# Staggering the two graphs of a pair by half a half turn, with the attention mask written into PSUM by ScalarE

## The chip, the cores and the metric

The kernel runs on 1 core of one Trainium2 chip. The metric is the time in device microseconds of one execution. Before the change it is 1511.86 us, the median of 3 runs (1510.89 to 1518.85). TensorE is PE in the profile, VectorE DVE, ScalarE ACT, GpSimd POOL, and SyncE, which here issues every DMA, SP (its queue is SPq).

## The reference

32 graphs of 256 nodes with 256 features each, and a 256 x 256 adjacency per graph, go through five layers. All five are masked attention over the nodes, a residual sum and a layer normalisation:

```python
def attention_layer(x, adj, ...):            # layers 0 and 4: one head of width 256
    sc = jnp.einsum('bld,bmd->blm', x @ Wq, x @ Wk) * scale
    sc = jnp.where(adj == 0, -jnp.inf, sc)
    w = jax.nn.softmax(sc, axis=-1)
    y = x + jnp.einsum('blm,bmd->bld', w, x @ Wv) @ Wo + bo
    return layer_norm(y, gamma, beta)
# layer 1: the same with 8 heads of width 32 (q, k, v with biases)
# layers 2, 3: one head, q and k of width 128 with biases, scores / sqrt(128),
#              the attention acts on x itself, then @ Wc.T, residual, layer norm
```

The result is the x of all 32 graphs after layer 4.

## The kernel before

**Tiling.** A tile has 128 partitions, so that a graph's 256 x 256 matrix is two chunks (`C = 2`) side by side, 128 x 512 elements. Products that need fp32 accuracy are split into a high and a low part and cost three matmuls (lines 519 to 521). Each graph in work owns two PSUM banks, `bank[s][0]` and `bank[s][1]`; four graphs (slots `s`) are in work, so all eight banks are used.

**Steps.** A layer of a graph is a fixed sequence of steps. `turn` transposes x on PE; `project` and `values` multiply it with prepared weights; `score` adds the mask and the scores in bank 1; ACT takes exp (`score` on ACT), PE transposes the probabilities (`probs`), `attend` multiplies them with the values, and DVE and POOL do the normalisation (`stats`, `mean`, `norm`, `residual`). The mask is a bf16 tile of 0 and -1e30; PE adds it by a matmul with an identity, 512 columns wide (line 588 in `score`, line 636 in `head_score`), and this is the first matmul of the accumulation.

**Layer 1** has eight rounds per graph. In round r, `head_score` on PE waits until ACT has read the scores of round r - 1 out of bank 0, then multiplies the mask and the head's scores into it; DVE finds the row maximum (line 956); ACT takes exp twice into two precisions (lines 725 and 727, two instructions each); POOL forms the low part (line 1059); SP transposes it by a DMA (`flip`, line 443); PE multiplies it with the head's values into bank 1 (`head_output`, lines 653 and 654), and DVE sums three parts of it (line 962). The operands of `head_score` come from four `stack` DMAs for every two heads (line 435). After the eighth head DVE makes the denominators (lines 971 and 976) and POOL multiplies (line 1050).

**Order.** The graphs go in pairs, 16 of them. A half turn runs the young pair through layer 0 and the heads of layer 1, and beside it the old pair through the end of layer 1 and layers 2 to 4. The order on each engine is written out by hand: a table for every engine lists graph, step and layer (or head), for the first half turn, for a middle one, which is repeated, and for the last. In these tables `y` is the young and `o` the old pair, and the digit behind it the seat of the graph in its pair. Seats 0 and 1 of a pair do the same step nearly side by side; so both graphs' heads lie in the same stretch. All engines run in order and wait on semaphores.

Of the kernel before, what the change touches and what calls it, by code (L numbers as in the profile page):

```python
# [13 lines left out]
PAIR = 2  # L14
# [4 lines left out]
FIRST = 1  # L19

# [45 lines left out]
YOUNG, OLD = "young", "old"  # L66


def steps_of(table):

    rows = [row.split() for row in table.replace("\n", ",").split(",") if row.strip()]
    return [(YOUNG if who[0] == "y" else OLD, int(who[1]), step, int(n)) for who, step, n in rows]
# [13 lines left out]
"""),
    "DVE": steps_of("""
y0 values 0, y1 mask 0, y0 prep 0, y0 turn 0, y0 mask 0, y1 turn 0, y0 prep 1, y0 project 0, y0 prep 2
y1 project 0, y0 score 0, y0 split 0, y0 prep 3, y0 probs 0, y0 inverse 0, y1 score 0, y1 split 0, y0 attend 0
y0 stats 0, y0 mean 0, y1 probs 0, y0 norm 0, y1 inverse 0, y1 attend 0, y0 turn 1, y1 stats 0, y1 mean 0  # L90
y1 norm 0, y0 project 1, y1 values 0, y1 turn 1, y0 prep 4, y1 project 1, y0 head_score 0, y0 values 1
y1 values 1, y0 prep 5, y0 head_score 1, y1 head_score 0, y0 prep 6, y0 head_score 2, y1 head_score 1, y0 prep 7
y1 head_score 2, y1 head_output 0, y0 head_output 0, y0 head_score 3, y0 head_output 1, y1 head_score 3
y0 prep 8, y1 head_output 1, y0 head_score 4, y1 head_score 4, y0 prep 9, y0 head_output 2, y1 values 2
y1 head_output 2, y0 head_score 5, y1 head_score 5, y1 head_output 3, y0 prep 10, y0 head_output 3
y1 head_score 6, y0 head_score 6, y0 prep 11, y0 values 2, y1 head_output 4, y1 head_score 7, y1 head_output 5
y0 head_output 4, y0 head_score 7, y0 head_output 5, y0 prep 12, y1 head_output 6, y0 head_output 6
y1 head_output 7, y0 head_output 7, y0 probs 1
"""),
    "ACT": steps_of("""  # L100
y0 turn 0, y1 turn 0, y0 project 0, y1 project 0, y0 values 0, y0 score 0, y1 values 0, y0 probs 0, y1 score 0
y1 probs 0, y0 turn 1, y0 project 1, y1 turn 1, y1 project 1, y0 values 1, y0 head_exp 0, y1 values 1
y0 head_exp 1, y1 head_exp 0, y1 head_exp 1, y0 head_exp 2, y1 head_exp 2, y0 head_exp 3, y1 head_exp 3
y1 head_exp 4, y0 head_exp 4, y1 head_exp 5, y0 head_exp 5, y1 head_exp 6, y0 head_exp 6, y1 head_exp 7
y0 head_exp 7, y1 probs 1
"""),
# [998 lines left out]
```

## Time and profile before

| | before |
|---|---|
| median of 3 runs | 1511.86 us |
| the profiled execution's own time | 1509.76 us |
| its span, first to last instruction | 1508.0 us |
| PE, DVE, ACT, POOL busy | 1362.1, 1264.7, 914.4, 970.8 us |
| granted TensorE clock, mean | 0.975 |
| matmuls that lay the mask | 32 x 12 = 384 |

The page shows shares over the whole span, and the work is a repeated half turn between a beginning and an end, so the half turn is what to look at: DVE makes the mask of a pair's first graph at the same point of each one, and the distance of two such instructions is one half turn. A matmul's busy time overlaps that of the next; what one costs is read from the distance of two starts.

### The profile page before, as it was taken

Reading aid. Unit: us, or ns where it says so; the run is one execution under the profiler, and the core shown is the slowest. Engines: PE = TensorE matmul, PEld = TensorE weight load, DVE = VectorE, ACT = ScalarE, POOL = GpSimd, SP = SyncE. Lnnn points to the kernel's source line nnn. Section 1 sums busy time; section 2 is a strip of 40 time slices with the busy share of each in tenths; the row PEclk is TensorE's granted clock in tenths of the full one; section 3 lists DMA queues with packets and bytes.
Section 4 is the critical chain, followed back from the end, with each engine's and each line's share of the span. In section 5 each row is a group of like instructions: output and inputs, shape, how many; then the busy total and the mean of one; then the engine's idle time right before and its main releaser. Section 6 shows DMA issues by size and latency. Waiting matters only on the chain.

```text
span 1508.0 us, 32561 instructions
## 1 busy us (share of the span) xinstructions
PE 1362.1 (90%) x11345; PEld 1275.5 (85%) x11488; DVE 1264.7 (84%) x3283; ACT 914.4 (61%) x2369; POOL 970.8 (64%) x935
## 2 busy tenths in 40 slices
PE   7779899998989899898999989999898999999875
PEld 7559898988989898897988879898897989889765
DVE  6678898888889888888888888898888888888855
ACT  2436848575584757658475664847567484756732
POOL 1445767766676676667666766767677666667743
PEclk8879999999999999999999999999999999999998
DMA  4853909366390835639184572927447292753800
GB/s 137 185 116 74 179 30 187 66 144 116 86 175 29 178 76 132 128 78 180 31 168 83 116 140 56 186 54 151 95 116 145 58 185 54 150 96 85 147 14 15
DMA packets 339841, 167.45 MB, mean 111 GB/s; under 512 B 280672, under 2 KB 311008, under 8 KB 339680
## 3 DMA queue, kind: packets, MB, share of 16 engines
q1 hardware_dynamic: 339680, 165.37, 53.5%
q8 instruction: 93, 1.52, 0.4%
q14 instruction: 68, 0.56, 0.1%
HBM read 22.69 MB, written 8.39 MB: 21 GB/s over the span
## 4 chain that ended last, share of the span: by engine, by line
PE 50%; SPq 17%; ACT 10%; DMA 7%; POOL 6%; DVE 5%; issue 4%; POOLq 0%; DVEq 0%; ACTq 0%
PE bank L519 12%; PE bank L521 11%; PE bank L520 11%; SPq L435 11%; SPq L443 6%; DMA p_t<-p 4%; PE bank L624 4%; ACT p L725 4%; DMA stack<-parts 3%; PE bank L555 3%; PE bank L596 3%; PE bank L610 2%; ACT xt L727 2%; POOL xres L1022 2%; POOL y L1050 2%
## 5 line engine op out<-in xcount | busy, mean ns | idle before, releaser
L1065 POOL TENSOR_TENSOR rstd<-var_eps,half 128x2 f32<-128x2 f32 x160 | 113.4, 709 | 253.2 <-DVE var_eps L943 246.4
L725 ACT ACTIVATE p<-bank,head_max 128x256 f16<-128x256 f32 x512 | 220.6, 498 | 87.1 <-DVE head_max L956 70.2
L1022 POOL TENSOR_TENSOR xres<-y,row_g 128x512 f32<-128x512 f32 x160 | 205.9, 1287 | 41.7 <-DVE y L949 38.6
L1059 POOL TENSOR_TENSOR p<-xt,p 128x512 f16<-128x512 f32 x128 | 148.9, 1164 | 109.0 <-ACT xt L727 63.3
L1024 POOL TENSOR_TENSOR xres<-xres,row_b 128x512 f32<-128x512 f32 x160 | 209.1, 1307 | 12.6
L956 DVE TENSOR_REDUCE head_max<-bank 128x2 f32<-128x512 f32 x256 | 175.2, 685 | 38.6 <-PE bank L638 37.0
L1059 POOL TENSOR_TENSOR p<-prob,p 128x512 f16<-128x512 f32 x128 | 148.1, 1164 | 65.8 <-PE bank L654 50.8
L949 DVE TENSOR_SCALAR y<-bank,mean_var,rstd 128x256 f32<-128x256 f32 x320 | 157.0, 536 | 7.6 <-POOL rstd L1065 7.6
L519 PE MATMUL bank<-v,xt_hi 128*128 128x256 f32 x512 | 154.5, 302 | 8.1 <-DVE xt_lo L900 8.1
L519 PE MATMUL bank<-xt_hi,wh_qk 128*128 128x256 f32 x512 | 153.6, 300 | 8.2 <-DVE xt_lo L844 8.2
L638 PE MATMUL bank<-stack 128*128 128x256 f32 x512 | 148.8, 380 | 11.9 <-DMA stack<-parts 11.9
L707 ACT ACTIVATE prob<-bank,neg_max 128x256 f32<-128x256 f32 x256 | 120.1, 482 | 57.4 <-DVE neg_max L886 56.7
L521 PE MATMUL bank<-v,xt_lo 128*128 128x256 f32 x512 | 147.4, 288 | 0.0
L520 PE MATMUL bank<-g_hi,xt_hi 128*128 128x256 f32 x512 | 147.2, 287 | 0.0
L668 ACT ACTIVATE xt_hi<-bank 128x512 fp32r<-128x512 f32 x160 | 96.5, 615 | 83.0 <-PE bank L555 81.0
L653 PE MATMUL bank<-v_parts,p_t 128*128 128x99 bf16 x1024 | 112.1, 213 | 37.9 <-DMA p_t<-p 30.8
L520 PE MATMUL bank<-xt_lo,wh_qk 128*128 128x256 f32 x512 | 144.9, 283 | 0.0
L521 PE MATMUL bank<-xt_hi,wl_qk 128*128 128x256 f32 x512 | 144.8, 283 | 0.0
L924 DVE SCALAR_TENSOR_TENSOR bank<-bank,row_scale,xres 128x256 f32<-128x256 f32 x256 | 112.5, 485 | 31.4 <-PE bank L521 17.3
L653 PEld LDWEIGHTS bank<-v_parts,p_t 128*128 128x128 f16 x1024 | 84.8, 100 | 54.6 <-DMA p_t<-p 41.8
L844 DVE TENSOR_TENSOR xt_lo<-bank,xt_hi 128x512 fp32r<-128x512 f32 x160 | 109.6, 685 | 25.3 <-ACT xt_hi L668 24.6
L932 DVE BATCH_NORM_STATS2 stats<-bank 128x6 f32<-128x256 f32 x320 | 121.1, 420 | 4.0
(164 smaller groups left out, 4838.3 us busy)
## 6 DMA issues: line engine op xcount, KB each, us to landing
stack<-parts SPq DMA_DIRECT2D x512, 128.0 KB, 2.5
xin<-in_x SPq DMA_DIRECT2D x32, 256.0 KB, 3.1
adj_sb<-in_adj SPq DMA_DIRECT2D x32, 256.0 KB, 3.4
out<-xres SPq DMA_DIRECT2D x32, 256.0 KB, 2.1
p_t<-p SPq DMA_TRANSPOSE x256, 3.3
xt<-in_weights SPq DMA_DIRECT2D x8, 256.0 KB, 3.1
prob<-in_weights SPq DMA_DIRECT2D x7, 256.0 KB, 3.9
row_g<-in_rows SPq DMA_DIRECT2D x5, 128.0 KB, 2.9
```

Of the source, the lines that this page charges most:

```text
L435: sp.dma_start(stack[s][32 * part:32 * part + 32, q % 2].bitcast(F32), parts[s][32 * q:32 * q + 32, first:first + step + 1:step].bitcast(F ...
L519: pe.matmul(dst, l_hi, r_hi, start=first, stop=False)
L520: pe.matmul(dst, l_hi, r_lo, start=False, stop=False)
L521: return pe.matmul(dst, l_lo, r_hi, start=False, stop=last)
L638: mm = pe.matmul(dst[:, c, :], stack[s][:, q % 2, 0, r % 2, c * P:(c + 1) * P], stack[s][:, q % 2, 1, r % 2, :], start=False, stop=(c == C ...
L653: pe.matmul(dst[:, c, :], p16_t[s][:, r % 2, c, 0, k, :], right, start=(k == 0), stop=False)
L725: act.activation(p16[s][:, r % 2, c, 0, :], two(s, 0)[:, c, :], ACT.Exp, bias=head_max[s][:, r, c:c + 1])
L949: a = dve.tensor_scalar(y[s][:, c, :], two(s, 1)[:, c, :], mean_var[s][:, c, 0:1], rstd[s][:, c:c + 1], ALU.subtract, ALU.mult)
L956: dve.tensor_reduce(head_max[s][:, r, :], two(s, 0), axis=AX.X, op=ALU.max, negate=True).then_inc(head_maxed[s], 1)
L1022: pool.tensor_tensor(xres[s][:, :, :], y[s][:, :, :], wide(f"g{l - 1}"), ALU.mult).then_inc(scaled[s], 1)
L1024: pool.tensor_tensor(xres[s][:, :, :], xres[s][:, :, :], wide(f"b{l - 1}"), ALU.add).then_inc(res_made[s], 1)
L1059: pool.tensor_tensor(p16[s][:, r % 2, :, 1, :], p32[s][r % 2][:, :, :], p16[s][:, r % 2, :, 0, :], ALU.subtract).then_inc(head_lo[s], 1)
```

## The change

The diff has four parts.

1. **Stagger.** The pair's second graph (seat 1) runs half a half turn later than the first. The middle table now has three ages: `y` (this pair), `o` (the one before) and `z` (the one before that). In one period PE does, for seat 0, `y0` layers 0 and 1 and `o0` layers 1 to 4 as before; seat 1 is shifted: `o1` does its heads in the first half and layer 2 in the second, `z1` does layers 3 and 4 in the first half, and `y1` starts in the second.
2. **Own orders at both ends.** The first table now covers the work up to the third pair (`a` and `b` are the first two pairs), the last one the last three pairs (`u`, `v`, `w`). The middle one is repeated 13 times.
3. **Mask by ScalarE.** For rounds 1 to 7 of a graph's heads and for layers 2 and 3 (`LAID`), ACT copies the mask tile into the PSUM bank (`lay` and `relay`), and the matmuls add to it. Round 0 and layers 0 and 4 keep the mask matmul. So 7 + 2 of the 12 mask matmuls of a graph go, and 9 ACT copies of 128x512 come, 288 of each in all.
4. **Heads in pairs.** The outputs of two heads stand side by side in bank 1, and DVE sums them with one instruction of twice the size: 128 in place of 256. The denominators take one instruction in place of two.

```diff
+LAID = (2, 3)
-YOUNG, OLD = "young", "old"
+AGES = {"y": 0, "o": 1, "z": 2}
+ENDS = {"a": 0, "b": 1, "u": -3, "v": -2, "w": -1}
...
 ORDERS = {
     "PE": steps_of("""
-y0 turn 0, y1 turn 0, o1 probs 1, o0 probs 1, o1 attend 1, o0 attend 1, y0 project 0, y0 values 0, y1 project 0
...
+y0 turn 0, o1 head_score 0, o0 probs 1, z1 turn 3, o0 attend 1, z1 project 3, o1 head_score 1, z1 values 3
...
+def all_turns(turns, steps, first, order, last):
+    pairs = 2 * turns
+    for row in first:
+        do(steps, *row)
+    for h in range(2, pairs - 1):
+        for age, *row in order:
+            do(steps, h - age, *row)
+    for pair, *row in last:
+        do(steps, pairs + pair, *row)
...
             def score(s, i, l):
                 dst = two(s, 1)
-                pe.wait_ge(g_made[s], i * len(ONE_HEAD) + ONE_HEAD.index(l) + 1)
...
+                over = l in LAID
+                if over:
+                    pe.wait_ge(laid[s], i * len(LAID) + LAID.index(l) + 1)
+                else:
...
             def head_score(s, i, r):
-                if r >= 1:
-                    pe.wait_ge(head_exp[s], u * HEADS + r)
-                pe.matmul(bank[s][0][:, :], identb[:, :], mask[s][:, :, :].rearrange("p c n -> p (c n)"), start=True, stop=False)
+                if r == 0:
+                    pe.matmul(bank[s][0][:, :], identb[:, :], mask[s][:, :, :].rearrange("p c n -> p (c n)"), start=True, stop=False)
+                else:
+                    pe.wait_ge(mask_laid[s], u * (HEADS - 1) + r)
...
             def head_output(s, i, r):
-                u, dst = use(s, i), by_part(s)
+                u, dst = use(s, i), outputs(s)
...
-                else:
-                    pe.wait_ge(head_read[s], u * HEADS + r)
+                elif r % 2 == 0:
+                    pe.wait_ge(head_read[s], u * (HEADS // 2) + r // 2)
...
+            def relay(s, i, l):
+                if l not in LAID:
+                    return
+                act.wait_ge(g_made[s], i * len(ONE_HEAD) + ONE_HEAD.index(l) + 1)
...
+                act.activation(two(s, 1), mask[s][:, :, :], ACT.Copy).then_inc(laid[s], 1)
...
+            def lay_mask(s, i, r):
+                act.wait_ge(head_exp[s], use(s, i) * HEADS + r + 1)
+                act.activation(two(s, 0), mask[s][:, :, :], ACT.Copy).then_inc(mask_laid[s], 1)
...
             def head_output(s, i, r):
+                if r % 2 == 0:
+                    return
                 dve.wait_ge(head_done[s], use(s, i) * HEADS + r + 1)
...
-                dve.tensor_reduce(head_out[s][:, :, head_of(r), :], src, axis=AX.X, op=ALU.add).then_inc(head_read[s], 1)
+                dve.tensor_reduce(head_out[s][:, r // 2, :, :], src, axis=AX.X, op=ALU.add).then_inc(head_read[s], 1)
```

SP's queue in the middle of the program, before, where a half turn's heads begin: `stack0` and `p16_t0` belong to the graph of seat 0, `stack1` and `p16_t1` to that of seat 1.

```order
L435 DMA stack0<-parts0 32x2x512 x2
L435 DMA stack0<-parts0 32x1024
L435 DMA stack0<-parts0 32x2x512
L435 DMA stack1<-parts1 32x2x512 x2
L435 DMA stack1<-parts1 32x1024
L435 DMA stack1<-parts1 32x2x512
```

The same place after, for seat 1 (line 541 is the `stack`, line 549 the `flip` of the changed file):

```order
L549 DMA_TRANSPOSE p16_t0<-p160 128x8x128 x5
L541 DMA stack1<-parts1 32x2x512 x2
L541 DMA stack1<-parts1 32x1024
L541 DMA stack1<-parts1 32x2x512 x3
L541 DMA stack1<-parts1 32x1024
L541 DMA stack1<-parts1 32x2x512
L549 DMA_TRANSPOSE p16_t1<-p161 128x8x128
```

Before, the stacks of both graphs alternate at the head of the queue and the transposes of both follow mixed; after, one graph's stacks come when the other graph's transposes are nearly all issued.

ACT among the heads, before: `p160`, `prob0` and `xt0` are written for seat 0 of the young pair, `p161` and `prob1` for seat 1, and the other rows are steps of the old pair.

```order
L725 ACTIVATE p160<-bank00,head_max0 128x256 x2
L727 ACTIVATE prob0<-bank00,head_max0 128x256 x2
L690 ACTIVATE prob2<-bank21,col 128x256 x2
L725 ACTIVATE p161<-bank10,head_max1 128x256 x2
L727 ACTIVATE prob1<-bank10,head_max1 128x256 x2
L702 ACTIVATE v2<-bank20 128x512
L725 ACTIVATE p160<-bank00,head_max0 128x256 x2
L727 ACTIVATE xt0<-bank00,head_max0 128x256 x2
```

And after, among the heads of a seat 0 (lines 850 and 852 are the two exps, line 858 is `lay`):

```order
L850 ACTIVATE p160<-bank20,head_max0 128x256 x2
L852 ACTIVATE prob2<-bank20,head_max0 128x256 x2
L830 ACTIVATE xt1<-bank10 128x512
L858 ACTIVATE bank20<-mask2 128x512
L818 ACTIVATE v3<-bank30 128x512
L823 ACTIVATE prob3,total3<-bank31,neg_max3 128x256 x2
L850 ACTIVATE p160<-bank20,head_max0 128x256 x2
L852 ACTIVATE xt2<-bank20,head_max0 128x256 x2
```

Only one graph's rounds stand here now, and each has the copy of the mask between two rounds' exps, at times with a step of another graph in front of it.

## Rows read from the trace of the kernel before

**Rows 1.** The page: span, and the DMA engines' busy share in 40 slices, in tenths
```profile
span 1508.0 us, 32561 instructions
...
DMA  4853909366390835639184572927447292753800
```

**Rows 2.** Busy time in 13 half turns, a stretch without heads, one with heads
```profile
core 0: us, PE busy (x) PEld busy (x) DVE busy (x) ACT busy (x) POOL busy (x), PEclk, DMA share, GB/s
195.00:1347.20 1152.20, 1072.70 (x9138) 1011.53 (x9254) 998.21 (x2602) 740.13 (x1924) 787.89 (x756) 0.99 0.56 114
...
633.60:669.90 36.30, 36.18 (x283) 35.48 (x285) 33.02 (x91) 17.60 (x46) 22.25 (x21) 1.00 0.15 42
669.90:717.90 48.00, 42.03 (x394) 38.45 (x399) 40.29 (x98) 38.13 (x102) 34.70 (x36) 1.00 1.00 178
```

**Rows 3.** SP's queue in that stretch: start, us, issues
```profile
666.47 10.52 SPq L435 DMA_DIRECT2D stack<-parts  x16
...
708.41 6.66 SPq L443 DMA_TRANSPOSE p_t<-p  x4
```

**Rows 4.** The longest wait of PE's weight load, whole span: total, times, longest
```profile
PEld bank L653 <- DMA p_t<-p: 41.8, 50, 3.6
```

**Rows 5.** PE's timeline at two head scores: start, us, instruction
```profile
1385.94 0.28 PE L521 MATMUL bank<-xt_hi,wl_qk 128*128 128x256 f32 x1
1386.06 0.39 PE L636 MATMUL bank<-mask,identb 128*128 128x512 bf16 x1
1386.10 0.58 PE L638 MATMUL bank<-stack 128*128 128x256 f32 x2
1386.53 0.39 PE L636 MATMUL bank<-mask,identb 128*128 128x512 bf16 x1
```

**Rows 6.** Groups by line: busy us, mean ns of one
```profile
L956 DVE TENSOR_REDUCE head_max<-bank 128x2 f32<-128x512 f32 x256 | 175.2, 685 | 38.6 <-PE bank L638 37.0
...
L668 ACT ACTIVATE xt_hi<-bank 128x512 fp32r<-128x512 f32 x160 | 96.5, 615 | 83.0 <-PE bank L555 81.0
...
L962 DVE TENSOR_REDUCE head_out<-bank 128x66 f32<-128x198 f32 x256 | 87.3, 352 | 15.2 <-PE bank L654 14.1 <-DVE col L833 0.2 <-DVE v_row L826 0.2
```

**Rows 7.** DVE's timeline: head maxima 0, 1 and 7 of one graph of seat 0
```profile
1383.38 0.69 DVE L956 TENSOR_REDUCE head_max<-bank 128x2 f32<-128x512 f32 x1
...
1387.69 0.68 DVE L956 TENSOR_REDUCE head_max<-bank 128x2 f32<-128x512 f32 x1
...
1420.91 0.68 DVE L956 TENSOR_REDUCE head_max<-bank 128x2 f32<-128x512 f32 x1
```

**Rows 8.** ACT's timeline, the exps behind the first of these
```profile
1384.11 0.84 ACT L725 ACTIVATE p<-bank,head_max 128x256 f16<-128x256 f32 x2 [0.58 <-DVE head_max L956]
1384.84 0.84 ACT L727 ACTIVATE prob<-bank,head_max 128x256 f32<-128x256 f32 x2
```

**Rows 9.** DVE's timeline: first head maximum of all, masks of pairs 2 and 15
```profile
46.53 0.69 DVE L956 TENSOR_REDUCE head_max<-bank 128x2 f32<-128x512 f32 x1 [0.36 <-PE bank L638]
...
195.01 0.41 DVE L851 TENSOR_SCALAR mask<-adj_sb 128x512 bf16<-128x512 int32 x1
...
1347.16 0.42 DVE L851 TENSOR_SCALAR mask<-adj_sb 128x512 bf16<-128x512 int32 x1
```

**Rows 10.** DVE's timeline at the end: layers 2 and 3 of seat 0, last normalisation
```profile
1440.53 0.69 DVE L844 TENSOR_TENSOR xt_lo<-bank,xt_hi 128x512 fp32r<-128x512 f32 x1 [0.23 <-ACT xt_hi L668]
...
1460.53 0.67 DVE L844 TENSOR_TENSOR xt_lo<-bank,xt_hi 128x512 fp32r<-128x512 f32 x1
...
1501.66 0.99 DVE L949 TENSOR_SCALAR y<-bank,mean_var,rstd 128x256 f32<-128x256 f32 x2 [0.81 <-POOL rstd L1065]
```

**Rows 11.** The end again: granted clock in a window, and PE's timeline
```profile
1490.00:1500.00 10.00, 6.20 (x41) 5.50 (x41) 7.04 (x20) 2.61 (x7) 3.21 (x3) 0.85 0.00 1
...
1497.11 0.41 PE L519 MATMUL bank<-v,xt_hi 128*128 128x256 f32 x1
1497.32 0.41 PE L520 MATMUL bank<-g_hi,xt_hi 128*128 128x256 f32 x1
```

More of the change, by code:

```diff
@@ L89 @@
[L89 to L93, printed above, removed]
@@ L102 @@
[L102 to L106, printed above, removed]
-    "POOL": steps_of("""
-y0 values 0, y0 residual 0, y1 values 0, y0 mean 0, y1 residual 0, y1 mean 0, y0 values 1, y1 values 1
-y0 head_exp 0, y0 head_exp 1, y1 head_exp 0, y1 head_exp 1, y1 head_output 0, y0 residual 1, y0 head_output 0
@@ new lines @@
+b0 head_output 5, a0 project 4, a1 project 2, a1 values 2, a1 score 2, a0 score 4, a1 probs 2, a0 values 4
+a1 attend 2, b0 head_output 6, a0 probs 4, b1 values 1, b0 head_output 7, a0 attend 4
+""", ENDS),
+    "DVE": steps_of("""
+a0 mask 0, a0 prep 0, a0 turn 0, a1 mask 0, a0 prep 1, a1 turn 0, a0 project 0, a0 prep 2, a0 values 0
+a0 score 0, a0 split 0, a0 prep 3, a0 probs 0, a0 inverse 0, a1 project 0, a0 prep 4, a0 attend 0, a0 stats 0
+a1 score 0, a0 mean 0, a1 values 0, a0 prep 5, a0 norm 0, a0 prep 6, a0 turn 1, a0 prep 7, a1 split 0
@@ new lines @@
+y1 attend 0, y0 head_output 2, y0 head_score 5, o1 turn 2, o0 values 4, y0 head_output 3, o1 project 2
+y0 head_score 6, o1 values 2, o1 score 2, y1 turn 1, o0 score 4, y0 head_score 7, y0 head_output 4
+y0 head_output 5, o1 probs 2, y1 project 1, o1 attend 2, o0 probs 4, y0 head_output 6, y1 values 1
+y0 head_output 7, o0 attend 4
+""", AGES),
+    "DVE": steps_of("""
+y0 turn 0, o0 attend 1, o0 stats 1, o1 head_score 1, z0 norm 4, o0 mean 1, y0 mask 0, z1 score 3, o0 norm 1
+z1 split 3, y0 project 0, o1 head_score 2, o0 turn 2, z1 probs 3, z1 inverse 3, y0 score 0, y0 split 0
@@ L186 @@
+""", AGES),
 }
@@ L226, in head_of, with do @@
     return r // 2 + 4 * (r % 2)
-def half_turn(order, steps, young, old):
-    for who, seat, step, n in order:
-        if step not in steps:
-            continue
-        at = young if who == YOUNG else old
-        if at is not None:
-            steps[step](at[0] * PAIR + seat, at[1], n)
-def all_turns(engine, turns, steps, first, order, last):
-    half_turn(first, steps, (0, 0), None)
-    for i in range(turns - 1):
-        half_turn(order, steps, (1, i), (0, i))
-        half_turn(order, steps, (0, i + 1), (1, i))
-    half_turn(order, steps, (1, turns - 1), (0, turns - 1))
-    half_turn(last, steps, None, (1, turns - 1))
+def do(steps, pair, seat, step, n):
+    if step in steps:
+        steps[step](pair % 2 * PAIR + seat, pair // 2, n)
+def all_turns(turns, steps, first, order, last):
[7 more added lines that the diff above has]
+        do(steps, pairs + pair, *row)
 def is_first(s, i):
```

415 lines of the change are left out of this document (260 added, 155 removed).

## Prediction

> **What bounds the kernel now.** I read the page first, then busy time by stretches, then the waits, then single stretches of the timeline. The page [rows 1] shows the DMA engines swinging between 0 and 9 tenths, so the span is no even mixture. DVE's masks of pairs 2 and 15 [rows 9] stand 1152.15 us and 13 half turns apart: 88.6 us each. In those 13, PE is busy 1072.70, its weight load 1011.53, DVE 998.21, ACT 740.13 us [rows 2], a half turn 82.5, 77.8, 76.8 and 56.9.
>
> The two stretches below it [rows 2] are the point. Without heads PE is busy 36.18 of 36.30 us, with 0.15 of the DMA engines used: PE alone is the bound, and DVE with 33.02 (91%) is close. With heads PE is busy 42.03 of 48.00 us and the DMA share is 1.00. SP's queue is nearly full as well: from the sixteen stacks at 666.47 to the end of the last four transposes at 715.07 [rows 3] it has the issues of both graphs. The longest wait of PE's weight load is for a transpose [rows 4]. So the heads of two graphs at once are held up by transfers and their issue, 6.0 us of PE's time in every half turn, while the other 40 us leave the DMA engines idle.
>
> **Part 1, the mask.** Two head scores start 0.47 us apart, 1386.06 and 1386.53 [rows 5]. Each is the mask and two matmuls of 256 columns; a product's matmul is 0.12 from the next start (1385.94 to 1386.06), so the mask costs 0.47 - 0.24 = 0.23 us. Of a half turn's 24 masks 18 go: 4.1 us of PE. In the stretch without heads that is time outright; among the heads some of it stood in idle time.
>
> The 18 copies on ACT are not in the trace in this form. Their nearest row is the copy of 128x512 out of PSUM, 0.615 us [rows 6]; bounds are an exp pair's step of 0.73 (two 128x256, 1384.11 to 1384.84, [rows 8]) and half of it, 0.37. I take 0.615: 11.1 us a half turn. ACT then has 68.0 us, which is no bound unless it is late. It is in the chain of the rounds, though. One round by its rows: 0.73 from the head maximum's start to the exps (1383.38 to 1384.11, [rows 7, 8]), 1.57 for these (to 1385.68), 0.46 for the scores, about 0.2 of signals (an estimate from the gaps between those rows): 3.0 us. After, 0.23 less and 0.615 more: 3.4. What queues behind a copy on ACT is the next step of the other graphs, at most 0.6 us late, and PE waits for that only where it has nothing else.
>
> **Part 2, the stagger.** It adds no instruction. A graph's eight rounds now get half a period, 5 us each against the 3.4, and PE has products of the other graphs between two scores. Transfers spread: 0.56 of 88.6 us [rows 2] is 50 us of DMA work in a half turn, 0.61 of 81 us. On SP the sixteen stacks of two graphs, 10.52 us in a block [rows 3], become two blocks at different times. So I let the heads' idle share of PE fall to that of the other stretch, 36.18 of 36.30, or 99% with some slack.
>
> New waits: between two scores of the `y0` graph the new order has PE steps of down to 2.1 us (`attend 1`, `turn 4`, `head_output 1`, `probs 0`) and three of 3.1 to 3.4, where the round takes 3.4 and more if DVE or ACT are busy. Bounds are 0 and 8.6 us (14 rounds by 0.615, nothing beside them). I take 1.8, near the first: 1.3 at the short gap and a little at the others.
>
> Period: (82.5 - 4.1) / 0.99 + 1.8 = 81.0 us.
>
> **Part 3, the pairs of heads on DVE.** A sum of 198 elements a partition takes 352 ns, a maximum over 512 takes 685 [rows 6]; on the line between, 396 elements take 562. Eight of these for sixteen of 352 ns save 1.1 us a half turn, the halved denominators some tenths. DVE has about 75.3 us, 93% of 81: a little over the 91% which it reaches without heads, so it hides nothing and allows not much less than 81. At 91% the period would be 82.7.
>
> **Part 4, the ends.** Before: 195.0 us to pair 2, 1152.2, then 160.8 to the end [rows 1, 9]. After, the beginning is the chain of graph `a0`: first maximum at 46.5 as now [rows 9], seven rounds of the 4.31 us measured from 1383.38 to 1387.69 [rows 7] 30, last round's transposes and sums 8, the end of layer 1 8, three layers of 20.0 (1440.53 to 1460.53, two graphs at work, [rows 10]) less 4 for the last normalisation, which stands in the next period: 148. It ends with less done than now (the second graph of pair 1 has its heads still ahead), which is paid at the end. The end is one period, then the last graph alone: its first stacks 3, rounds 30, tail and end of layer 1 16, three layers at 18 (20.0 less the other graph's part; bounds 17 and 20) 54, residual and store 5 (1501.66 to 1508.0 less the normalisation, [rows 10, 1]): 81 + 108 = 189, 28 more than now. Both ends together are 337 against 356; bounds 317 and 360.
>
> A lone graph keeps PE less busy. In the last layers before, with two graphs, the granted clock was 0.85 in a window, and matmuls 0.21 apart in place of 0.12 [rows 11]: the level of 1.2 GHz for that time. If the whole of three layers of 38 matmuls ran so, it would be 0.09 x 114 = 10 us more; that is in the upper bound. The Trainium skill says that halved is the array's default and that activity releases it ("TensorE: Matmul & The Clock Gate", Part 1: The HAM clock gate). The trace agrees here: PE at 6.20 of 10 us, clock 0.85.
>
> **Sum.** 148 + 13 x 81.0 + 189 = 1390 us of span, and 1.8 around it (1509.76 - 1508.0): 1392. The profiled execution lies 2.1 us under the median of 1511.86, less than 0.15%, and I make no correction.
>
> **Rivals.**
>
> A. *Only the masks go.* PE's idle time keeps its size because the new copies hold the rounds as the transfers did: 88.6 - 4.1 = 84.5, at most 86. Then 148 + 13 x 84.5 + 192.5 + 1.8 = 1441, up to 1462. For it: ACT has 38.13 of 48.00 us in the heads' stretch [rows 2], and in-order queues at 84%. Against: the copies spread over the whole period.
>
> B. *PE gets still denser.* The weight load shows it better than the matmuls: 35.48 of 36.30 us without heads (98%), 38.45 of 48.00 (80%) with them [rows 2]. Of its 77.8 us between none and 4.1 go with the masks; with 2 gone it is 75.8 / 0.98 = 77.3 us a period: 148 + 13 x 77.3 + 185.3 + 1.8 = 1340. Against: DVE would have 97%, which no row shows. The Trainium skill calls matmul busy time a bad metric and names the share of LDWEIGHTS instead ("Trainium Kernel Development and Optimization", Performance Expectations); by that rule the result is B, by PE's busy row the forecast.
>
> C. *Slower: the rounds of the two seats in series.* Now both graphs' rounds run at the same time; after, sixteen rounds stand one behind the other in a period. The graph of seat 0 took from 1383.38 to 1420.91 [rows 7] for seven rounds, 5.36 each; with the copy's 0.615 it is 5.97, sixteen are 95.6 us: 148 + 14 x 95.6 + 108 + 1.8 = 1596. The rounds decide from 148 + 14 T + 108 = 1508 on, T = 89.4 or 5.6 us a round. For it: 5.36 is the only average in the trace. Against: it was taken with the DMA engines at 1.00; the first round took 4.31.
>
> D. *No change.* The steady part gains as forecast but PE's and DVE's in-order queues block each other at new places for 8 us a period, or the gain of A is eaten by ends 40 us longer: some 1505.
>
> **Chances.** Forecast (1370 to 1425) 0.53, A 0.20, B 0.16, C 0.07, D 0.04. All but C and D are faster: 0.89; within 0.5% of now (about what a measurement of this kernel can tell from no change) 0.03; slower 0.08. The likeliest case's own range comes from periods of 79.5 to 83.5; for 8 in 10 I take most of A and of B: 1345 to 1460.
>
> **What would show it.** Right: masks of seat 0 about 81 us apart; PE busy share at 95% or more in every slice of the middle, DMA at an even 0.6, no slices of 0 and 9; the waits of PE for transposes and stacks down to a third; copies of about 0.6 us on ACT, DVE's sums at about 0.56. Wrong: PE waiting in the head scores for ACT's copies (A, C), slices of PE that fall where a seat 0 has its rounds, or an end longer than 200 us after the last pair's first mask.

## The result: 1459 us, faster, but by less than half of the forecast

The changed kernel takes 1458.99 us (median of 4 runs, 1456.36 to 1464.91) and the kernel before 1512.71 us beside it (4 runs): a ratio of 0.964 with an interval of 0.960 to 0.968. The direction is as forecast. The time lies outside the likeliest case (1370 to 1425) and inside the range for 8 in 10 (1345 to 1460) by 1 us, which is luck: one of the four runs took 1464.91. The likeliest value, 1392, is 67 us too low, and the gain is 54 us where 120 were forecast.

The page of the changed kernel, its first lines (rows of the second block are slices, in tenths):

```profile
span 1454.5 us, 32128 instructions
...
PE 1319.1 (91%) x11200; PEld 1230.4 (85%) x11200; DVE 1266.4 (87%) x3123; ACT 1074.6 (74%) x2657; POOL 966.9 (66%) x935
...
PE   7787999999999999999999999999999999999774
PEld 6676988988998898899898899889888989988663
DVE  6776899999999999999999999998999999899753
...
PEclk9798999999999999999999999999999999999986
DMA  6466375554747475575656546574646547565400
```

The DMA engines no longer swing between 0 and 9 tenths as in [rows 1]; the stagger does what it was made for. The steady part is even: PE and DVE are at 9 in nearly every slice.

DVE's timeline has the masks of seat 0 of pairs 2 and 15, which answer to [rows 9]:

```profile
173.67 0.42 DVE L981 TENSOR_SCALAR mask<-adj_sb 128x512 bf16<-128x512 int32 x1
...
1260.21 0.43 DVE L981 TENSOR_SCALAR mask<-adj_sb 128x512 bf16<-128x512 int32 x1
```

They are 1086.5 us apart, 13 half turns of 83.58 us. Before it was 88.6, and the forecast was 81.0. Busy time in four windows (the beginning, these 13 half turns, one more, the rest; columns as in [rows 2]):

```profile
0.00:173.70 173.70, 137.37 (x1019) 123.41 (x1020) 126.08 (x312) 96.53 (x231) 77.84 (x83) 0.91 0.58 130
173.70:1260.20 1086.50, 1032.15 (x9018) 971.02 (x9017) 1005.41 (x2471) 869.09 (x2157) 784.79 (x755) 1.00 0.59 121
1260.20:1343.80 83.60, 79.78 (x693) 74.52 (x691) 77.07 (x190) 66.52 (x167) 60.41 (x59) 1.00 0.60 115
1343.80:1454.50 110.70, 69.80 (x477) 61.44 (x475) 57.87 (x153) 42.48 (x106) 43.82 (x40) 0.83 0.19 39
```

So the error of span, 64.5 us (1454.5 against 1390), has three parts: the beginning 173.7 for 148 (26 us), thirteen half turns of 83.58 for 81.0 (33.5), the end 194.3 for 189 (5). A half turn has PE busy 79.4 us (95%), DVE 77.3 (92.5%), ACT 66.9 and POOL 60.4.

PE's waits inside the 13 half turns, longest first (total, times, longest):

```profile
PE bank L723 <- DVE g_hi L1024: 21.1, 26, 1.4
PE bank L625 <- DVE xt_lo L1030: 7.4, 26, 0.3
PE bank L723 <- ACT prob L823: 6.4, 13, 0.5
PE bank L663 <- DVE y L1079: 4.4, 13, 0.3
...
PE bank L753 <- ACT bank L858: 2.9, 13, 0.2
PE bank L748 <- DMA stack<-parts: 2.6, 5, 0.9
```

Transfers have 2.6 us left there, of the 52.3 us of the whole view. The weight load's wait for the transposed probabilities, 41.8 us in [rows 4], is 2.3 over the whole span (next fence, with that for the stacks). What PE waits for now is mostly DVE, 37.1 of the 52.3 us; the copies of the mask (line 858) cost it 2.9 us in 13 half turns.

```profile
PEld bank L748 <- DMA stack<-parts: 6.9, 8, 2.1
PEld bank L769 <- DMA p_t<-p: 2.3, 3, 1.5
```

The sizes of the single instructions came out as forecast. ACT's copies and DVE's sums, by line (busy us, mean ns):

```profile
L858 ACT ACTIVATE bank<-mask 128x512 f32<-128x512 bf16 x224 | 137.0, 612 | 2.7
L839 ACT ACTIVATE bank<-mask 128x512 f32<-128x512 bf16 x64 | 38.5, 602 | 2.0
```

```profile
L1094 DVE TENSOR_REDUCE head_out<-bank 128x132 f32<-128x396 f32 x128 | 71.4, 558 | 0.0
L1073 DVE TENSOR_TENSOR var_eps<-mean_var,eps 128x2 f32<-128x2 f32 x160 | 60.5, 378 | 5.5
L1041 DVE SCALAR_TENSOR_TENSOR row_scale<-neg_max,inv_total 128x2 f32<-128x2 f32 x64 | 28.0, 438 | 2.2
L981 DVE TENSOR_SCALAR mask<-adj_sb 128x512 bf16<-128x512 int32 x32 | 22.8, 711 | 4.5 <-issue 4.5
```

The last three lines were not in the forecast. Nothing was changed in them, and before they were shorter:

```profile
L943 DVE TENSOR_TENSOR var_eps<-mean_var,eps 128x2 f32<-128x2 f32 x160 | 46.7, 292 | 5.5
L851 DVE TENSOR_SCALAR mask<-adj_sb 128x512 bf16<-128x512 int32 x32 | 14.5, 452 | 4.1 <-issue 4.1
L911 DVE SCALAR_TENSOR_TENSOR row_scale<-neg_max,inv_total 128x2 f32<-128x2 f32 x64 | 11.6, 182 | 2.2
```

Together they grew by 38.5 us, 111.3 for 72.8. That is more than the fourth part of the change saved by the same busy times, 21.1 us (the sums' line went from 87.3 to 71.4, the first of the denominators' from 21.6 to 16.4), and DVE's total did not fall (1264.7 us before, 1266.4 after). The timelines of DVE and of POOL around one addition of epsilon (`var_eps`) show why:

```profile
601.72 0.96 DVE L1073 TENSOR_TENSOR var_eps<-mean_var,eps 128x2 f32<-128x2 f32 x1
602.60 0.68 DVE L1030 TENSOR_TENSOR xt_lo<-bank,xt_hi 128x512 fp32r<-128x512 f32 x1
```

```profile
601.49 1.17 POOL L1188 TENSOR_TENSOR p<-xt,p 128x512 f16<-128x512 f32 x1 [2.72 <-ACT xt L852]
602.76 0.70 POOL L1194 TENSOR_TENSOR rstd<-var_eps,half 128x2 f32<-128x2 f32 x1
```

An addition of two numbers a partition takes 0.96 us: it begins while POOL's subtraction runs and ends 0.02 us after that has ended (601.49 + 1.17 = 602.66, and 602.68). Of the 160 additions the 57 that began with POOL idle took 160 to 165 ns; of the 103 that began during a POOL instruction not one ended before it. Of the 64 row scales 34 began with POOL idle (160 ns) and 30 beside it (480 ns and more). The Trainium skill states this ("SBUF — State Buffer", Who interferes with whom): DVE shares a pair of ports with GpSimd, and an instruction of DVE with two SBUF inputs (beside a GpSimd instruction that reads SBUF), or in a two-port mode, contends for it; whichever issues first has the pair for its whole instruction, and the other is blocked. The trace agrees with it; the forecast did not weigh it.

### The profile page after: what moved, and what is told of

Its sections match the earlier page's. It is cut to its first block, busy times and chain, and to the rows that moved or that the text cites. A ratio compares the mean times of both kernels' runs of the same rounds, so it can differ in the third digit from the quotient of the medians.

```text
span 1454.5 us, 32128 instructions
## 1 busy us (share of the span) xinstructions
PE 1319.1 (91%) x11200; PEld 1230.4 (85%) x11200; DVE 1266.4 (87%) x3123; ACT 1074.6 (74%) x2657; POOL 966.9 (66%) x935
## 4 chain that ended last, share of the span: by engine, by line
PE 61%; DVE 23%; ACT 8%; issue 5%; DMA 1%; SPq 1%; POOL 0%; DVEq 0%; POOLq 0%
PE bank L625 15%; PE bank L626 13%; PE bank L627 13%; DVE bank L1054 4%; PE bank L753 3%; DVE stats L1062 3%; PE bank L723 3%; PE bank L663 3%; PE bank L737 2%; DVE y L1079 2%; PE bank L708 2%; PE bank L769 2%; ACT prob L823 2%; DVE head_max L1086 2%; DVE neg_max L1016 2%
## 5 line engine op out<-in xcount | busy, mean ns | idle before, releaser
L850 ACT ACTIVATE p<-bank,head_max 128x256 f16<-128x256 f32 x512 | 214.3, 472 | 72.6 <-DVE head_max L1086 70.3
L1153 POOL TENSOR_TENSOR xres<-xres,row_b 128x512 f32<-128x512 f32 x160 | 204.8, 1280 | 12.6
L858 ACT ACTIVATE bank<-mask 128x512 f32<-128x512 bf16 x224 | 137.0, 612 | 2.7
L1054 DVE SCALAR_TENSOR_TENSOR bank<-bank,row_scale,xres 128x256 f32<-128x256 f32 x256 | 112.5, 484 | 30.1 <-PE bank L627 12.7
L753 PE MATMUL bank<-stack 128*128 128x256 f32 x512 | 114.9, 305 | 15.7 <-ACT bank L858 15.6
L625 PEld LDWEIGHTS bank<-v,xt_hi 128*128 128x128 f32 x512 | 99.1, 194 | 27.1 <-issue 20.8
```

Source lines behind the costliest of these rows:

```text
L625: pe.matmul(dst, l_hi, r_hi, start=first, stop=False, skip_group_check=over)
L753: mm = pe.matmul(dst[:, c, :], stack[s][:, q % 2, 0, r % 2, c * P:(c + 1) * P], stack[s][:, q % 2, 1, r % 2, :], start=False, stop=(c == C ...
L850: act.activation(p16[s][:, r % 2, c, 0, :], two(s, 0)[:, c, :], ACT.Exp, bias=head_max[s][:, r // 2, c, r % 2:r % 2 + 1])
L1054: a = dve.scalar_tensor_tensor(two(s, 1)[:, c, :], two(s, 1)[:, c, :], row_scale[s][:, c:c + 1], xres[s][:, c, :], ALU.mult, ALU.add)
L1153: pool.tensor_tensor(xres[s][:, :, :], xres[s][:, :, :], wide(f"b{l - 1}"), ALU.add).then_inc(res_made[s], 1)
```

## Experiments

Half turns are taken between the masks of pairs 2 and 15, as above. First all in one table; "per half turn" is the busy row of a window of these 13 half turns, divided by 13. Each half turn is read from one profiled execution. In e9 the 13 half turns have the instructions and the order of the changed kernel's, and they measure 83.82, so that differences of about 0.25 us say nothing. (Most runs lack the records of some 95 mask matmuls; left out of the changed kernel's trace they take less than 0.1 us off PE's column.)

| run | us | ratio to before (interval) | half turn | PE, DVE, ACT per half turn |
|---|---|---|---|---|
| changed kernel | 1459.0 | 0.964 (0.960 to 0.968) | 83.58 | 79.4, 77.3, 66.9 |
| e1 add on POOL | 1448.1 | 0.956 (0.954 to 0.959) | 82.71 | 78.7, 73.7, 66.7 |
| e2 less TensorE | 1445.9 | 0.954 (0.952 to 0.956) | 83.01 | 76.8, 77.6, 67.0 |
| e3 mask by TensorE | 1485.5 | 0.980 (0.978 to 0.983) | 85.82 | 82.5, 77.5, 57.2 |
| e4 before, add on POOL | 1511.5 | 0.998 (0.996 to 1.000) | | |
| e5 both lighter | 1431.5 | 0.946 (0.944 to 0.949) | 82.40 | 76.5, 73.7, 66.9 |
| e6 no power | 1478.7 | 0.978 (0.975 to 0.980) | 85.20 | 79.8, 78.9, 67.0 |
| e7 single sums | 1460.5 | 0.965 (0.963 to 0.968) | 83.82 | 79.4, 77.7, 66.9 |
| e8 before, mask copies | 1600.3 | 1.058 (1.055 to 1.060) | 95.02 | 83.7, 76.6, 67.5 |
| e9 lone beginning | 1536.2 | one run | | |
| e10 one operand | 1451.7 | 0.958 (0.955 to 0.960) | 83.30 | 79.2, 77.0, 66.9 |
| e11 short rounds | 1429.5 | 0.943 (0.941 to 0.946) | 81.94 | 78.6, 75.3, 55.9 |
| e12 three lighter | 1392.7 | 0.918 (0.916 to 0.921) | 79.68 | 75.1, 72.5, 55.9 |

The first theory was that DVE, made longer by its waits for POOL, sets the half turn. The rivals were TensorE and the rounds with the copies in them.

**e1, the addition of epsilon on POOL.**

```diff
-                dve.wait_ge(mean_made[s], 2 * n - 1)
-                dve.tensor_tensor(var_eps[s][:, :], mean_var[s][:, :, 1], eps[:, :], ALU.add).then_inc(mean_made[s], 1)
+                pool.wait_ge(mean_made[s], 2 * n - 1)
+                pool.tensor_tensor(var_eps[s][:, :], mean_var[s][:, :, 1], eps[:, :], ALU.add).then_inc(mean_made[s], 1)
                 pool.wait_ge(mean_made[s], 2 * n)
```

> The changed kernel with one small step moved: variance plus epsilon (160 additions of two numbers a partition) is done on GpSimd, ahead of its power, and no longer on VectorE. In the changed kernel's profile these take 60.5 us of VectorE, 3.8 us a half turn, most of it spent waiting for a running GpSimd instruction. Theory 1 (VectorE, 77.3 of 83.6 us busy and in order, sets the half turn since the transfers no longer do; its waits for GpSimd took back what the pair sums saved): the half turn falls to 80 to 81.5 us, where TensorE's 79.4 us stops it, and the time from 1459 to 1405 to 1430 us. Rival 2 (TensorE, 79.4 of 83.6 us busy, is at its floor and VectorE's waits are only where its idle time shows): 1450 to 1460 us, the half turn still 83 or more. Rival 3 (the rounds of mask copies on ScalarE hold it): 1450 to 1460 us as well.

DVE lost 3.6 us a half turn, and the half turn fell by 0.87, a quarter of it. That is between theory 1 and its rivals. It leaves nothing out and is faster than both other kernels; the intervals of e1 and of the changed kernel do not touch.

**e2, TensorE lighter.**

```diff
-                            mm = three(dst[:, c, :], pt_hi[s][:, k, q], pt_lo[s][:, k, q],
-                                       v[s][:, k, :], v_lo[s][:, k, :], k == 0, k == C - 1)
+                            pe.matmul(dst[:, c, :], pt_hi[s][:, k, q], v[s][:, k, :], start=(k == 0), stop=False)
+                            mm = pe.matmul(dst[:, c, :], pt_lo[s][:, k, q], v[s][:, k, :], start=False, stop=(k == C - 1))
```

> The changed kernel with work left out on TensorE: the product of the probabilities' high part with the low part of the values is not made (a third of the one-head attention products; 32 matmuls of 256 columns a half turn, 0.12 us each, 3.8 us). VectorE and ScalarE keep all their work. Theory 1 (VectorE sets the half turn): 83.6 falls by under 1 us, 1440 to 1458 us. Rival 2 (TensorE at its floor): it falls by 3 to 3.8 us, to about 80, and the time to 1400 to 1412 us. Rival 3 (the rounds hold it): no change, 1450 to 1460 us.

The half turn fell by 0.57 us for 3.8 us of matmuls. TensorE, busy 95% of the time by its row in the changed kernel, does not set the half turn. In e2's 13 half turns its row falls to 93% and its idle time grows:

```profile
169.30:1248.40 1079.10, 998.88 (x8526) 923.60 (x8603) 1008.24 (x2472) 870.75 (x2158) 784.43 (x755) 1.00 0.60 121
```

**e3, the mask by TensorE again**, in the changed kernel. The mask matmul stands ahead of every score, `lay` and `relay` do nothing:

```diff
-                if r == 0:
-                    pe.matmul(bank[s][0][:, :], identb[:, :], mask[s][...], start=True, stop=False)
-                else:
-                    pe.wait_ge(mask_laid[s], u * (HEADS - 1) + r)
+                if r > 0:
+                    pe.wait_ge(head_exp[s], u * HEADS + r)
+                pe.matmul(bank[s][0][:, :], identb[:, :], mask[s][...], start=True, stop=False)
```

> The changed kernel with the mask part undone and the stagger and the pair sums kept: TensorE adds the mask again in all 24 scores of a half turn (18 more matmuls of 512 columns, 0.23 us each, 4.1 us), and ScalarE makes no copies of it (18 of 0.612 us less, 11.0 us). Theory 1 (VectorE sets the half turn at 83.6): TensorE then has 83.5 us of work and becomes the bound, 84.3 to 85.5 a half turn, 1470 to 1490 us. Rival 2 (TensorE already sets it): 4.1 more, 87.7 a half turn, about 1520 us. Rival 3 (the copies in the rounds hold it): no more than now, 1440 to 1462 us.

85.82: 2.2 us a half turn more, 26.5 us in all. Stagger and pair sums alone take the half turn from 88.6 to 85.8, and the copies from there to 83.6.

**e4, the same step as in e1 moved in the kernel before.**

> The kernel before, with the same single step moved as in the run on the changed kernel: variance plus epsilon on GpSimd and not on VectorE (46.7 us of VectorE in its profile, 2.9 us a half turn). Theory 1 (VectorE decides only after the stagger; before, the transfers of the heads do, and TensorE alone in the rest): 1500 to 1515 us. If VectorE's work counts in both kernels alike: 1465 to 1475 us.

1511.5 against 1515.3 beside it: 0.2%. Before, a lighter DVE gave almost nothing, as theory 1 said; e1 and e2 say that after the change it is not the only bound either.

**e5, e1 and e2 together** (both diffs as above).

> The changed kernel with both edits of the first two runs: variance plus epsilon on GpSimd (3.8 us a half turn off VectorE), and the product of the probabilities' high part with the values' low part left out (3.8 us off TensorE). Alone the first took the half turn from 83.6 to 82.7, the second to 83.0, so neither engine sets it by its total. Theory 4 (a weave: in some stretches of the half turn TensorE is the bound and VectorE idles, in others the reverse, so one alone lighter only moves the wait): both together give much more than the sum of 1.5, a half turn of 79.5 to 81 and 1405 to 1425 us. Theory 5 (a graph's own chain: the orders give each graph two half turns from its first transposes to its last normalisation, so the half turn is half that chain, whatever the engines' totals): the sum, 82.1, and 1433 to 1440 us.

The half turn is 82.40, 1.2 under the changed kernel, where the sum of the two is 1.4; that is no difference, and e5's mean clock in these half turns was 0.995 where the changed kernel's was 1.00. In whole time the two together gave 27.5 us, alone 10.9 and 13.1. Theory 4 in its simple form, two engines taking turns, wanted 79.5 to 81 and is wrong. The chain that ended last shows where the gain went. Its shares of the span by engine, in the changed kernel, in e1 and in e5:

```profile
PE 61%; DVE 23%; ACT 8%; issue 5%; DMA 1%; SPq 1%; POOL 0%; DVEq 0%; POOLq 0%
```

```profile
PE 60%; ACT 11%; DVE 10%; POOL 10%; issue 4%; DMA 3%; SPq 2%; DVEq 0%; POOLq 0%; ACTq 0%
```

```profile
PE 49%; POOL 16%; DVE 13%; ACT 10%; issue 5%; DMA 5%; SPq 2%; POOLq 0%; DVEq 0%; ACTq 0%
```

In the changed kernel nearly a quarter of the chain is DVE. Take 3.6 us a half turn from DVE and the chain runs over POOL and ACT; take 3.8 from PE as well and POOL, ACT and the transfers hold 31% of it. The path is a different one in each kernel, and hardly shorter.

**e6, no power.** The constant one stands where the reciprocal of the deviation stood, and POOL has no instruction there:

```diff
-                dve.wait_ge(rstd_made[s], n)
+                dve.wait_ge(mean_made[s], 2 * n)
...
-                    a = dve.tensor_scalar(y[s][:, c, :], two(s, 1)[:, c, :], mean_var[s][:, c, 0:1], rstd[s][:, c:c + 1],
+                    a = dve.tensor_scalar(y[s][:, c, :], two(s, 1)[:, c, :], mean_var[s][:, c, 0:1], one[:, 0:1],
```

> The changed kernel with the power left out: the normalised rows are not multiplied by the reciprocal of their deviation (a constant of one stands there), so VectorE's normalisation follows its own addition of epsilon without GpSimd's instruction of 0.71 us and two signals between. TensorE and VectorE keep their work; a graph's chain gets 5 times about 0.9 us shorter. Theory 4 (weave of TensorE and VectorE): the normalisations wait only 6 us in all for the power, so 0 to 0.6 us a half turn less, 1448 to 1459 us. Theory 5 (a graph's chain of two half turns): 4.5 / 2 = 2.2 us a half turn less, 1420 to 1430 us.

Slower, against both theories: 85.20. A shorter chain of each graph bought nothing, so theory 5 falls as it was put. DVE's line of the additions got longer, and with it two of PE's waits for DVE in the 13 half turns:

```profile
L1073 DVE TENSOR_TENSOR var_eps<-mean_var,eps 128x2 f32<-128x2 f32 x160 | 85.4, 534 | 5.5
```

```profile
PE bank L625 <- DVE xt_lo L1030: 16.4, 39, 1.0
PE bank L625 <- DVE xt_lo L974: 8.3, 12, 0.7
```

The line grew from 60.5 to 85.4 us: 116 additions where it was 103 began beside a running POOL instruction, and these took longer. The two waits were 7.4 and 4.2 us before this edit; together they are 1.0 us a half turn longer. DVE has 1.6 us a half turn more than in the changed kernel, and the half turn is 1.6 longer. So here a longer DVE seems to show in full; it is one run, in which POOL's work changed too.

**e7, single sums.**

```diff
-                dve.tensor_reduce(head_out[s][:, r // 2, :, :], src, axis=AX.X, op=ALU.add).then_inc(head_read[s], 1)
+                for b in range(2):
+                    a = dve.tensor_reduce(head_out[s][:, r // 2, b::2, :], src[:, b::2], axis=AX.X, op=ALU.add)
+                a.then_inc(head_read[s], 1)
```

> The changed kernel with the sums of a pair of heads made in two VectorE instructions of half the size again (198 elements a partition, 0.352 us each, for one of 0.558): 18.7 us more of VectorE in all, 1.2 a half turn, and nothing else. Theory 4: a quarter to all of it shows, 0.3 to 1.2 us a half turn, 1463 to 1478 us. Theory 5: under 0.3, 1457 to 1463 us.

0.24 us a half turn, no more than e9 differs by. DVE's busy time on the page rose by 6.5 us (1272.9) and not by 18.7: two such sums one behind the other overlap, and their line is busy 79.8 us where the pair sums' is 71.4. The pair sums are worth 1.5 us of 1459, which is inside the measurement.

**e8, the mask part alone in the kernel before.** ACT copies right behind the exps and behind the projections of layers 2 and 3:

```diff
                 a.then_inc(head_exp[s], 1)
+                if r < HEADS - 1:
+                    act.wait_ge(head_exp[s], u * HEADS + r + 1)
+                    act.activation(two(s, 0), mask[s][:, :, :], ACT.Copy).then_inc(mask_laid[s], 1)
```

> The kernel before with the mask part alone: its own order and its two graphs of a pair side by side, but the mask of head rounds 2 to 8 and of layers 2 and 3 copied into PSUM by ScalarE right behind the exponentials (or the projection), and TensorE's 18 mask matmuls of a half turn gone. If TensorE's time counts in full (4.1 us a half turn, as the prediction had it): 1445 to 1460 us. If the heads' stretch is held by transfers and the longer round (0.4 us each) stands against it: 1490 to 1530 us, a half turn of 87.5 to 89.5.

5.8% slower, beyond every expectation. (In layers 2 and 3 part of the mask is not in the scores of this run, as I read it; the instructions are those described.) PE's longest waits in its 13 half turns:

```profile
PE bank L642 <- ACT bank L737: 70.8, 87, 1.8
PE bank L657 <- DMA p_t<-p: 23.7, 22, 1.8
```

With both graphs' rounds side by side PE stands 71 us behind the copies, 5.4 a half turn; in the changed kernel it is 2.9 us in all 13. The granted clock fell as well, to a mean of 0.95 in these half turns (0.99 in the kernel before), and PE is busy 83.7 us with 18 matmuls fewer, where it was 82.5. The same 288 copies cost 88 us without the stagger, the lower clock included, and give 26 with it. Neither part's worth can be read alone.

**e9, the beginning of graph a0 alone.** In the first tables a0's steps (its fourth layer excepted) and the weights' preparation stand ahead of all others.

> The changed kernel with only the order of its beginning changed: on every engine the steps of graph a0 (up to its third layer's end) and of the weights' preparation stand ahead of those of the three other graphs, so that a0's chain is measured alone; the whole is slower for it, and its time is not the point. Read in the changed kernel: first head maximum 48.7, eighth 83.0, layer 2's low part of the transposed rows 104.4, layer 3's 126.2. If the other graphs' work held the chain up (the forecast's terms were those of a lone graph): eighth maximum 28 to 31 us after the first, layer 3's row at 105 to 115. If the chain itself is that long: within 3 us of the rows of the changed kernel. The whole time: 1500 to 1560 us, since the other graphs' work then comes after it.

DVE's timeline: a0's first and eighth head maximum, then the first step of layers 2 and 3.

```profile
45.54 0.69 DVE L1024 TENSOR_REDUCE head_max<-bank 128x2 f32<-128x512 f32 x1 [0.71 <-PE bank L691]
...
76.62 0.69 DVE L1024 TENSOR_REDUCE head_max<-bank 128x2 f32<-128x512 f32 x1 [3.12 <-PE bank L691]
...
97.69 0.69 DVE L912 TENSOR_TENSOR xt_lo<-bank,xt_hi 128x512 fp32r<-128x512 f32 x1 [1.84 <-ACT xt_hi L722]
...
116.68 0.69 DVE L912 TENSOR_TENSOR xt_lo<-bank,xt_hi 128x512 fp32r<-128x512 f32 x1 [1.84 <-ACT xt_hi L722]
```

The rows of the changed kernel are 48.72, 82.96, 104.38 and 126.23. Alone: rounds 31.1 (forecast 30), end of layer 1 21.1 (forecast 16), a layer 19.0 (forecast 20). The forecast's terms put the start of layer 3 at 112.5 (46.5 + 30 + 16 + 20); alone it is at 116.7, in the changed kernel at 126.2. So up to there the lone chain is 4 us over the forecast's terms, and the other three graphs add 9.5. But the two chains did not run at the same clock. From the first maximum to layer 3, alone and in the changed kernel (the clock is the third number from the end):

```profile
45.50:116.70 71.20, 30.22 (x161) 22.11 (x160) 26.33 (x62) 22.21 (x51) 18.06 (x19) 0.61 0.31 63
48.70:126.20 77.50, 59.33 (x458) 51.56 (x458) 54.74 (x123) 56.05 (x135) 41.63 (x43) 0.87 0.66 136
```

Alone, PE is busy 42% of the time and has a mean clock of 0.61. So the 4 us can be the clock's and need not be terms that were too small, and what the other graphs cost is likely more than 9.5. From there to the mask of pair 2 it took 47.4 us where 36 were forecast (two layers less 4); that part lies behind what this run shows.

**e10, one operand from SBUF.**

```diff
-                dve.tensor_tensor(var_eps[s][:, :], mean_var[s][:, :, 1], eps[:, :], ALU.add).then_inc(mean_made[s], 1)
+                dve.tensor_scalar(var_eps[s][:, :], mean_var[s][:, :, 1], EPS, None, ALU.add).then_inc(mean_made[s], 1)
```

and the row scale as two `tensor_scalar` of one number a partition.

> The changed kernel with two small VectorE steps written so that each instruction has one operand tensor from SBUF: epsilon as a constant of the instruction (160 instructions, still of two numbers a partition), and the row scale in two instructions of one number with per-partition scalars (128 for 64). If VectorE's stretched instructions wait for a running GpSimd instruction only where they take two operands from SBUF: the epsilon line falls from 60.5 to about 26 us (0.16 each), the row scale from 28.0 to about 20, VectorE by some 42 in all, and the time as in the run with the addition on GpSimd or a little lower, 1440 to 1452 us. If every small VectorE instruction waits for GpSimd: lines and time unchanged, 1455 to 1465 us.

```profile
L1075 DVE TENSOR_SCALAR var_eps<-mean_var 128x2 f32<-128x2 f32 x160 | 64.9, 406 | 5.5
...
L1042 DVE TENSOR_SCALAR row_scale<-neg_max,inv_total 128x1 f32<-128x1 f32 x128 | 21.4, 209 | 2.3
```

Half a miss. With a constant and two numbers a partition the addition waits for POOL as before (102 of 160 began beside a POOL instruction, and none of these ended before it). With one number a partition the row scale does not wait at all: 61 of 128 began beside POOL, and all took 202 to 217 ns. But two of 209 are no less than one of 438. The time is 7 us under the changed kernel; 13 half turns that are 0.28 us shorter, about what e9 differs by, make 4 of that. In the two profiled executions the beginning is 0.9 us shorter and the end 1.6; what made them so stays open.

**e11, short rounds.**

```diff
-                for c in range(C):
-                    a = act.activation(p32[s][r % 2][:, c, :], two(s, 0)[:, c, :], ACT.Exp, bias=...)
```

and POOL subtracts from a constant.

> The changed kernel with work left out on ScalarE: the second pair of exponentials of each head round (the 32-bit copy, 0.73 us) is not made, and GpSimd subtracts the first from a constant. ScalarE loses 11.7 of 66.9 us a half turn and each of a half turn's sixteen rounds is 0.73 us shorter; the other engines keep their work. Rival C as it now stands (sixteen rounds one behind another, 4.0 to 6.7 us each, make the half turn): 8 to 11 us a half turn less, down to where TensorE stops it near 80: 1395 to 1412 us. Theory 6 (no single bound: paths over all engines lie within a few us of each other, so an engine that gets lighter gives about a quarter, one that gets heavier costs all of it): 0.5 to 2 us a half turn, 1428 to 1452 us.

81.94, within theory 6 and far from rival C. ACT lost 11.0 us a half turn and DVE 2.0 (it met POOL at other moments); the half turn fell by 1.6.

**e12, e5 and e11 together.**

> The edits of the run with both VectorE and TensorE lighter (half turn 82.4, 1431 us) and of the run with short rounds together: 3.8 us less on VectorE, 3.8 on TensorE, 11.7 on ScalarE, a half turn. If the rounds were what was left there (its chain ran over ScalarE, GpSimd and transfers): 75 to 78 us a half turn and 1330 to 1375 us, held by TensorE's and VectorE's 75. Theory 6: 80 to 81.9 a half turn, 1400 to 1425 us.

79.68, a little below theory 6's range and above that of the rounds. The sum of e1, e2 and e11 alone would be 0.87 + 0.57 + 1.64 = 3.1; together they gave 3.9. So relief roughly adds up over the engines, and no single bound appears.

## Why the prediction went wrong

**Right.** The transfers' waits went, and DMA is even. The copy is 612 ns (forecast 615, from [rows 6]) and the sum 558 (562). Part 1's 18 mask matmuls and part 2's idle time both paid, each about half of what was forecast. Rival A, a half turn of 84.5, is near in size, but its cause, copies that hold the rounds, is not there: 2.9 us of PE's wait in 13 half turns. Rival B's weight load is busy 74.7 of 83.58 us (89%), not 98%. The forecast's own sign for being right, PE at 95% or more, came true as a mean (95.0%) at 83.58 us: it could not tell this from 81.

**Near by luck.** The end is 5 us over the forecast, 2.6 of it the longer period. The last graph's 110.7 us after that (108 forecast) are errors that cancel: its first maximum comes 6.9 us before the period's end where 3 us after it were forecast, the rounds take 33.0 for 30, and from the eighth maximum to layer 2 it is 24.4 for 16.

**The step that failed in the steady part** is "So I let the heads' idle share of PE fall to that of the other stretch, 36.18 of 36.30, or 99% with some slack". It took all of PE's 6.0 us of idle time among the heads for time "held up by transfers and their issue". PE's waits in the 13 half turns of the kernel before (195.0 to 1347.2 us), its three longest:

```profile
PE bank L653 <- DMA p_t<-p: 24.1, 34, 1.9
PE bank L636 <- DMA stack<-parts: 14.0, 12, 1.8
PE bank L610 <- DVE g_hi L894: 12.1, 13, 1.2
```

That view has 75.9 us in all, 5.8 a half turn. Transfers are only 43.7 of it (3.4 a half turn); DVE is 17.2, ACT 11.4, POOL 3.6. After the change transfers are 2.6, but DVE is 37.1 and ACT 12.6. So the transfers' part went, as forecast; the rest did not, and PE's waits for DVE doubled. In the forecast's terms: PE busy 78.4 us, 0.8 idle and 1.8 of new waits make 81.0; measured are 79.4 busy and 4.2 idle, 83.6. Idle time is 1.6 us of the 2.6 us error. The other 1.0 is the masks, which took 3.1 us off PE's busy row (82.5 in e3, 79.4 in the changed kernel) and not 4.1.

PE's busy row is not PE's work either: e6 and e11 have the same matmuls (11105 records each), and PE is busy 79.8 us of a half turn of 85.20 in the one and 78.6 of 81.94 in the other, at clocks of 0.997 and 1.00. An estimate: at the median distance of two starts of each shape in the changed kernel's trace (0.120 us for the commonest, 256 columns of fp32), and 0.23 for a mask, the matmuls of a half turn add up to 72 us. PE at 95% could lose 3.8 us and give back 0.57 (e2). What is left by the runs is a path over PE, DVE and ACT in their fixed orders, with other paths within a few us; that is concluded from e1, e2, e5, e11 and e12, none of which shows a bound of its own, and no run isolates the path. The 5.3 us that the stagger was to bring (82.5 / 0.99 = 83.3 from 88.6) were 2.8, by e3 and with the pair sums, and the 4.1 us of the masks were worth 2.2.

**The DVE term.** "DVE has about 75.3 us, 93% of 81 ... so it hides nothing". The 93% came true, but at 77.3 us: the savings of the pair sums were there, and DVE's new waits for POOL took them. They are a part of the miss and not all of it: 3.6 us a half turn less of DVE gave back 0.87 (e1). The forecast's aside, "At 91% the period would be 82.7", is near by luck, since it rests on 75.3 us; 77.3 at 91% would be 85.0.

**New waits, 1.8 us.** Measured where they were put, at scores behind copies: 0.2 us a half turn. That is so although a round of seat 0 took 4.5 us and not the 3.4 of the forecast (eight maxima from 625.0 to 656.3 us). The longer waits are at the transposes and products behind DVE (21.1, 7.4, 4.4 and 4.2 us of that view), 2.9 us a half turn for all of DVE where it was 1.3 before.

**The beginning, 148.** It was worked out as the chain of one graph, from rows near the end of the kernel before. It took 26 us more: 2 to the first maximum, 12 from there to layer 3 and 12 behind it. Two things that the chain left out are on record, the work of the other graphs (e9) and the clock; how the 26 us divide between them is open. PE is busy 137.4 us up to the beginning's end, 35.2 of them before the first maximum: 102.2 in the 125.0 us from there, at a mean clock of 0.89. In the forecast 101.5 us were left for them. At the rate of the 13 half turns (1032.15 us for 9018 matmuls) the 794 matmuls of that stretch would be 91 us, an estimate, or 90% of 101.5; so the work alone does not rule out 148, and by the same estimate some 11 us of PE's time are clock and waiting. The clock was 0.91 of the full 2.4 GHz as a mean of the beginning, and 0.72 and 0.60 in its two lowest windows of 10 us:

```profile
50.00:60.00 10.00, 4.01 (x19) 2.44 (x20) 7.67 (x18) 5.49 (x14) 3.36 (x4) 0.72 0.36 73
60.00:70.00 10.00, 8.32 (x55) 7.74 (x54) 7.20 (x20) 4.43 (x11) 2.42 (x3) 0.60 0.67 143
```

PE was busy 4.01 us in the first of these and got 0.60 in the second, most of it at 1.2 GHz.

**What stays open.** Which path holds the half turn, and whether another order of the same instructions gets nearer to 81, since no run here changed the order of the steady part of the changed kernel alone; how the beginning's 26 us divide; and whether e12's parts truly give a little more together than apart.

## What to carry to other kernels

Before idle time is counted as won, add up what the engine waits for in it: here 3.4 of 5.8 us a half turn were the transfers', and the rest did not go with them. When two engines stand above 90%, forecast from the path over all engines, not from the busiest one: here an engine made lighter gave a quarter of it or less. For a beginning or an end, ask which other work shares the chain's engines and what clock a stretch with a less busy PE was granted. Before counting a saving on VectorE, look whether its small instructions will meet longer ones on GpSimd.

## What the hardware did that was not expected

A VectorE addition of 128 x 2 numbers that takes 160 ns took up to 961 ns, and a row scale up to 1070, where it began beside a running GpSimd instruction; most of them ended 15 to 25 ns after that one. Both take two operands from SBUF. A `tensor_scalar` with a constant on two numbers a partition was held in the same way (e10); one on one number with per-partition scalars was not, nor were the reciprocals of two numbers a partition (145 to 165 ns with GpSimd running or idle). The same addition on GpSimd took 203 ns:

```profile
L1192 POOL TENSOR_TENSOR var_eps<-mean_var,eps 128x2 f32<-128x2 f32 x160 | 32.4, 203 | 128.7 <-DVE mean_var L1070 127.8
```
